# An attention and feed-forward block: the k sum read from its PSUM bank, batch 1's kv product behind batch 0's output products, and a later first clip of W2

## The chip, the cores and the metric

One Trainium2 chip, all 8 cores, the same program on each with its own two sequences (called batch 0 and batch 1 below). The metric is the device time of the slowest core in microseconds, as the median of several runs. Engines are named TensorE (PE in the profile), VectorE (DVE), ScalarE (ACT), GpSimd (POOL) and SyncE (SP, which here only starts transfers).

## The reference

x has the shape 16 x 512 x 256, fp32, so each core has two sequences of 512 rows. With 16 heads of 16 columns:

```python
q, k, v = proj(Wq, bq), proj(Wk, bk), proj(Wv, bv)          # x @ W.T + b, per head
q_kern = exp(q - max over the head); k_kern = exp(k - max over the head)
kv = einsum('bhsd,bhse->bhde', k_kern, v)
k_sum = sum(k_kern over rows)
y = einsum('bhqd,bhde->bhqe', q_kern, kv) / (einsum('bhqd,bhd->bhq', q_kern, k_sum) + 1e-6)
x1 = layernorm(x + y @ Wo.T + bo)
W1q, W2q = clip(round(W / (mean|W| + 1e-5)), -1, 1)
out = layernorm(x1 + relu(x1 @ W1q.T + b1) @ W2q.T + b2)
```

## The kernel before

A sequence is four tiles (j) of 128 rows; its 256 columns are two halves (c, or h for heads). PSUM has eight banks of 512 fp32 columns, all in one tensor `ps`. Each engine runs a list of steps written out by hand; the lists below are the order of work, and semaphores join them.

**Attention.** TensorE makes q and k of every tile. VectorE adds the bias and takes each head's maximum, GpSimd subtracts it (`qk_less_top`), ScalarE takes exp (`exp_tile`) into `qk_exp`. GpSimd adds up k over the tiles (`k_over_tiles`); a product with ones (`k_total`) then leaves the k sum in every partition, in columns 0 to 255 of bank KV[b]. ScalarE copies it to `k_sum` (`k_sum_out`), VectorE multiplies q by it and sums per head for the denominators, and divides q (`q_normalise`).

v isn't formed. G = x.T @ k (`g_half`, copied by `gt_out` to `gt`), and kv = Wv @ G (`kv_product`, into columns 256 to 511 of bank KV[b]). `kv_finish` on VectorE adds bv times the k sum and masks what lies outside the heads. M = kv @ Wo.T (`m_product`, copied out per half by `m_out`). The transposes of q (`q_transpose`, copied by `qt_out` per half) and M give the attention's output (`o_product(b, t)`, tiles 2t and 2t + 1). For each of its four products of a half bank the stationary operand is a tile of `q_t`, the moving one is `m`.

**First norm.** VectorE: `residual1(b, t)`, `statistics1(b, t)`; GpSimd: `rstd_1(b, t)`; then `normalise1`. Tiles 0, 1 of batch 1 are normalised by ScalarE, which needs `mean_shift1(1)` of VectorE first; all others by VectorE. x1 is transposed on TensorE (`x1_transpose`), copied out by ScalarE rounded (`x1_high`) and the rest by VectorE (`x1_low`).

**Feed-forward.** `ffn1(b, chunks)` makes eight chunks of 128 hidden columns per batch, hi parts before lo parts, chunks 0 and 1 together. Chunk n goes to one of four banks, so from n = 4 it waits until chunk n - 4 has left its bank: for odd chunks that is VectorE's `h_parts`, for even ones ScalarE's `hidden` (with `h_low` on GpSimd behind it). `ffn2(b, j)` then sums over the chunks.

**Weights.** ScalarE sums |W| (`sums`), then scales and rounds each half (`w_round(i, half)`) and clips it by Sign (`w_clip(i, half)`, i = 0 for W1, 1 for W2). Every clip adds one to `w_quant`. GpSimd multiplies b1 by W2's quantised rows (`b1_times_w2(half)`), and that waits for clip 3 + half:

```python
            def b1_times_w2(half):

                pool.wait_ge(s_w["consts"], 16)
                pool.wait_ge(w_quant, 3 + half)
```

GpSimd's list after the attention is `x_plus_bo(0)`, `x_plus_bo(1)`, `b1_negative`, a cast, `rstd_1(0, 0)`, `rstd_1(0, 1)`, `b1_times_w2(0)`, `rstd_1(1, 0)`, `rstd_1(1, 1)`, and then `h_low` of batch 0. VectorE's list from batch 1's first norm on is `residual1(1, 0)`, `statistics1(1, 0)`, `x1_low(0)`, `mean_shift1(1)`, `residual1(1, 1)`, `statistics1(1, 1)`, `h_parts(0, 1)`, `normalise1(1, 1)`, `h_parts(0, 3)`, `h_parts(0, 5)`, `x1_low(1)`, `h_parts(0, 7)`.

Of the kernel before, what the change touches and what calls it, by code (L numbers as in the profile page):

```python
# [9 lines left out]
ALU = mybir.AluOpType  # L10
ACT = mybir.ActivationFunctionType
AX_X = mybir.AxisListType.X

P = 128
# [9 lines left out]
def attention_ffn_block(nc, x, lead_q, lead_k, lead_second, rest_second, x_second, w1_t, w2_t, wvo_t, consts, bo_b2, out):  # L24
# [4 lines left out]
    NJ = S // P  # L29
# [5 lines left out]
    with ExitStack() as ctx:  # L35
        def sb(name, shape, dt=F32):
            return ctx.enter_context(nc.sbuf_tensor(name, shape, dt))

        def per_batch(name, shape, dt=F32):
            return [sb(f"{name}{b}", shape, dt) for b in range(NB)]  # L40

        def sem(name):
            return ctx.enter_context(nc.semaphore(name))
# [36 lines left out]
        xs = per_batch("xs", [P, NJ, D])  # L80
        qk_exp = per_batch("qk_exp", [P, NJ, 2 * D])
        gt = per_batch("gt", [P, ND, D])
        k_sum = per_batch("k_sum", [P, D])
        kv_raw = per_batch("kv_raw", [P, D])
        kv_t = per_batch("kv_t", [P, D])
        m = per_batch("m", [P, ND, D])
# [10 lines left out]
        st2 = [stats[:, (NB + b) * NJ:(NB + b + 1) * NJ, :] for b in range(NB)]  # L97
        mv1 = per_batch("mv1", [P, NJ, 2])
        rstd1 = per_batch("rstd1", [P, NJ])
        shift1 = sb("shift1", [P, 2])  # L100
        mv2 = per_batch("mv2", [P, NJ, 2])
        rstd2 = per_batch("rstd2", [P, NJ])
        shift2 = per_batch("shift2", [P, NJ])
# [44 lines left out]
        exp_done = sem("exp_done")  # L148
        k_tok_ready = sem("k_tok_ready")
        ksum_done = sem("ksum_done")  # L150
        ksum_ready = sem("ksum_ready")
        g_done = sem("g_done")
        gt_ready = sem("gt_ready")
        q_times_ksum = sem("q_times_ksum")
# [98 lines left out]
        def _(pe):  # L253
            def mm(dst, lhs, rhs, start, stop):
                return nc.tensor.matmul(dst, lhs, rhs, start=start, stop=stop)  # L255
# [27 lines left out]
            def g_half(b, c):  # L283

                pe.wait_ge(s_x[b], 16)
                for j in range(NJ):
                    if c == 0:
                        pe.wait_ge(exp_done, NJ * b + j + 1)
                    last = mm(ps[:, G[b], c * D:(c + 1) * D], xs[b][:, j, c * P:(c + 1) * P],
                              qk_exp[b][:, j, D:2 * D], j == 0, j == NJ - 1)  # L290
                last.then_inc(g_done, 1)

            def kv_product(b):

                pe.wait_ge(gt_ready, b + 1)
                pe.wait_ge(ksum_ready, b + 1)

                if b == 1:
                    pe.wait_ge(w_scaled, 1)
                pe.wait_ge(s_w["wvo"], 16)  # L300
                for h in range(ND):
                    for c in range(ND):
                        last = mm(ps[:, KV[b], D + h * P:D + (h + 1) * P], wvo[:, 0, c, h * P:(h + 1) * P],
                                  gt[b][:, c, h * P:(h + 1) * P], c == 0, c == ND - 1)
                last.then_inc(kv_done, 1)

            def m_product(b):

                pe.wait_ge(kv_ready, b + 1)
                for h in range(ND):  # L310
                    mm(ps[:, M[b][h], 0:D], kv_t[b][:, h * P:(h + 1) * P], wvo[:, 1, h, :], True, True).then_inc(m_done, 1)
# [10 lines left out]

            def o_product(b, t):

                for j in (2 * t, 2 * t + 1):
                    for c in range(ND):
                        pe.wait_ge(m_ready, ND * b + c + 1)
                        pe.wait_ge(qt_ready, ND * b + c + 1)
                        last = mm(ps[:, O[b][t], (j % 2) * D:(j % 2 + 1) * D],
                                  q_t[b][:, c, j * P:(j + 1) * P], m[b][:, c, :], c == 0, c == ND - 1)  # L330
                last.then_inc(o_done, 1)

            def second_weight_total():
                pe.wait_ge(w_abs, 2)
                pe.wait_ge(qk_added, NB * NJ)
                mm(ps[:, GAMMA, 0:1], ones[:, :], wsum[:, :], True, True).then_inc(w_total, 1)

            def x1_transpose(b):

                for j in range(NJ):  # L340
                    if b == 0:
                        pe.wait_ge(x1_ready[0], j + 1)
                    elif j < 2:
                        pe.wait_ge(x1_ready[1], j + 1)
                    else:
                        pe.wait_ge(x1_ready[0], NJ + j - 1)
                    for c in range(ND):
                        last = nc.tensor.transpose(ps[:, XT[b][c], j * P:(j + 1) * P],  # L348
                                                   xs[b][:, j, c * P:(c + 1) * P], ident)
                        if j == NJ - 1:  # L350
                            last.then_inc(x1t_done, 1)
# [76 lines left out]
            k_total(1)  # L428
            kv_product(0)
            g_half(1, 1)  # L430
            second_weight_total()
            q_transpose(0)
            m_product(0)
            kv_product(1)
            o_product(0, 0)
            o_product(0, 1)
            q_transpose(1)
            m_product(1)
            o_product(1, 0)
# [18 lines left out]
        def _(act):  # L458
# [24 lines left out]
                act.wait_ge(w_rounded, 2 * i + half + 1)  # L483
                nc.scalar.activation(w_part(wq, i, half), w_part(w, i, half), ACT.Sign, bias=rounder[:, 1:2]).then_inc(w_quant, 1)

            def k_sum_out(b):
                act.wait_ge(ksum_done, b + 1)
                if b == 1:

                    act.wait_ge(w_scaled, 1)  # L490
                nc.scalar.copy(k_sum[b][:, :], ps[:, KV[b], 0:D]).then_inc(ksum_ready, 1)

            def gt_out(b):
                act.wait_ge(g_done, ND * b + ND)
                nc.scalar.copy(gt[b][:, :, :], halves(ps[:, G[b], :])).then_inc(gt_ready, 1)

            def m_out(b):
                for h in range(ND):
                    act.wait_ge(m_done, ND * b + h + 1)
                    nc.scalar.copy(m[b][:, h, :], ps[:, M[b][h], 0:D]).then_inc(m_ready, 1)  # L500

            def qt_out(b):
                for c in range(ND):
                    act.wait_ge(qt_done, ND * b + c + 1)
                    nc.scalar.copy(q_t[b][:, c, :], ps[:, QT[b][c], :]).then_inc(qt_ready, 1)

            def normalise1(b):

                act.wait_ge(shift1_done, 1)
                for j in range(2):  # L510
                    nc.scalar.activation(xs[b][:, j, :], xs[b][:, j, :], ACT.Identity, scale=rstd1[b][:, j:j + 1],
                                         bias=shift1[:, j:j + 1]).then_inc(x1_ready[1], 1)

            def x1_high(b):
                for c in range(ND):
# [21 lines left out]
                exp_tile(0, j)  # L537
            exp_tile(1, 0)
            exp_tile(1, 1)
            k_sum_out(0)  # L540
            exp_tile(1, 2)
            sums(0)
            exp_tile(1, 3)
            gt_out(0)
            sums(1)
            k_sum_out(1)
            w_round(0, 0)
            w_clip(0, 0)
            gt_out(1)
            qt_out(0)  # L550
            m_out(0)
            w_round(0, 1)
            w_clip(0, 1)
            w_round(1, 0)
            qt_out(1)
            m_out(1)
            w_clip(1, 0)
            x1_high(0)
            w_round(1, 1)
            hidden(0, 0)  # L560
            normalise1(1)
# [13 lines left out]
        def _(dve):  # L575
# [13 lines left out]
                qk_top(b, j)  # L589

            def q_by_k_sum(b):
                dve.wait_ge(ksum_ready, b + 1)
                nc.vector.tensor_tensor(qk_sum[:, :, :], qk_exp[b][:, :, 0:D],
                                        k_sum[b][:, :].unsqueeze(1).to_broadcast([P, NJ, D]),
                                        ALU.mult).then_inc(q_times_ksum, 1)

            def denominators(b):
# [19 lines left out]
            def kv_finish(b):  # L617

                dve.wait_ge(kv_done, b + 1)
                if b == 0:  # L620
                    dve.wait_ge(s_w["consts"], 16)
                for h in range(ND):
                    d = slice(h * P, (h + 1) * P)
                    nc.vector.scalar_tensor_tensor(kv_raw[b][:, d], k_sum[b][:, d], bv_col[:, h:h + 1],
                                                   ps[:, KV[b], D + h * P:D + (h + 1) * P], ALU.mult, ALU.add).then_inc(kv_biased, 1)
                dve.wait_ge(kv_biased, ND * b + ND)
                nc.vector.tensor_tensor(heads(kv_t[b][:, :]), heads(kv_raw[b][:, :]),
                                        mask.unsqueeze(2).to_broadcast([P, HEADS, HD]), ALU.mult).then_inc(kv_ready, 1)

# [29 lines left out]
            def mean_shift1(b):  # L659

                dve.wait_ge(rstd1_done, 2 * b + 1)
                nc.vector.scalar_tensor_tensor(shift1[:, :], mv1[b][:, 0:2, 0], -1.0, rstd1[b][:, 0:2], ALU.mult,
                                               ALU.mult).then_inc(shift1_done, 1)

            def normalise1(b, t):
# [53 lines left out]
            den_reciprocals(0)  # L719
            q_normalise(0)  # L720
            weight_scale(0)
            kv_finish(0)
            q_by_k_sum(1)
            denominators(1)
            den_reciprocals(1)
            weight_scale(1)
            q_normalise(1)
            kv_finish(1)
            residual1(0, 0)
            statistics1(0, 0)  # L730
            residual1(0, 1)
            statistics1(0, 1)
            normalise1(0, 0)
            normalise1(0, 1)
            residual1(1, 0)
            statistics1(1, 0)
# [20 lines left out]
        def _(pool):  # L757
# [87 lines left out]
            k_over_tiles(0, 1)  # L845
            qk_less_top(0, 3)
            k_over_tiles(0, 2)
            qk_less_top(1, 0)
            k_over_tiles(0, 3)
            qk_less_top(1, 1)  # L850
            qk_less_top(1, 2)
            qk_less_top(1, 3)
# [66 lines left out]
```

## Time and profile before

| | us |
|---|---|
| median of 3 runs (lowest to highest) | 88.17 (88.12 to 88.18) |
| the profiled execution's own time | 88.84 |
| its span, the slowest core's (all cores) | 87.0 (85.1 to 87.0) |
| TensorE busy in the span | 81.2 (93%) |
| GpSimd, VectorE, ScalarE busy | 44.5, 55.4, 41.8 |

The span runs from the first to the last instruction of a core. Busy time is an engine's own; what sets the end is read from the chain of waits and from the time lines of the engines. Almost every product carries line 255, the helper `mm`, so products are told apart by their operands and by time.

### The profile page before, as it was taken

To read this page: it belongs to the slowest core of one execution; us is meant where nothing else is said; L and a number is where in the kernel's file an instruction comes from. 1 tells how busy PE (TensorE), PEld (TensorE's weight loads), DVE (VectorE), ACT (ScalarE), POOL (GpSimd) and SP (SyncE) were. 2 spreads that over 40 slices of the span, in tenths; PEclk is the share of its full clock that TensorE was granted. 3 is DMA by queue.
4 is the path that set the end of the run, shared out by engine and by line. 5 is a ranking of instruction groups with operands and counts; after the bars stand their busy time and mean duration, and the time that the engine had idled before them with its cause. 6 is when DMAs were issued, how large, how long until landed. Compare 5 with 4: busy or idle time off the path is not lost.

```text
span 87.0 us, 1130 instructions; the slowest of 8 cores (85.1 to 87.0 us)
## 1 busy us (share of the span) xinstructions
PE 81.2 (93%) x382; PEld 67.8 (78%) x382; DVE 55.4 (64%) x115; ACT 41.8 (48%) x62; POOL 44.5 (51%) x64
## 2 busy tenths in 40 slices
PE   6998999999999999999999999999999999999900
PEld 6985246666888989888688888888889999999800
DVE  0000099966999499968769898966786029545560
ACT  5000005334878888964827596888660000732220
POOL 2000037999599208003473358379509999843320
PEclk9999888888888888888888888888888888888888
DMA  1989999996100591930000000000001999016111
GB/s 33 279 179 284 361 234 288 365 406 218 43 0 0 82 165 23 174 46 4 0 0 0 0 8 0 0 4 0 0 0 23 171 166 134 0 68 234 60 60 60
DMA packets 4854, 9.07 MB, mean 104 GB/s; under 512 B 368, under 2 KB 3056, under 8 KB 4848
## 3 DMA queue, kind: packets, MB, share of 16 engines
q1 hardware_dynamic: 2736, 6.90, 24.9%
q0 software_dynamic: 2112, 2.10, 16.7%
q8 instruction: 3, 0.05, 0.3%
q14 instruction: 3, 0.02, 0.1%
HBM read 5.85 MB, written 1.05 MB: 79 GB/s over the span
## 4 chain that ended last, share of the span: by engine, by line
PE 80%; DMA 10%; issue 2%; DVE 2%; SPq 1%; POOL 1%; POOLq 1%; DVEq 0%
PE ps L255 75%; DMA rest_sb<-rest_second 10%; PE ps L319 2%; PE ps L348 2%; SPq L224 1%; POOLq L35 1%; POOL rstd L826 1%; DVE stats L701 1%; DVE xs L699 1%; DVE xs L709 0%; POOL shift L831 0%; DVE mv L703 0%; DVEq L698 0%
## 5 line engine op out<-in xcount | busy, mean ns | idle before, releaser
L255 PE MATMUL ps<-w2q,h_lo 128*128 128x256 f32 x64 | 17.1, 305 | 0.0
L255 PE MATMUL ps<-w2q,h_hi 128*128 128x256 f32 x64 | 17.1, 305 | 0.0
L760 POOL TENSOR_TENSOR qk_pre<-qk_pre,qk_max 128x512 f32<-128x512 f32 x8 | 9.4, 1176 | 12.7 <-DVE qk_max L585 12.7
L255 PEld LDWEIGHTS ps<-w2q,h_hi 128*128 128x128 f32 x64 | 14.1, 221 | 0.0
L255 PEld LDWEIGHTS ps<-w2q,h_lo 128*128 128x128 f32 x64 | 14.1, 221 | 0.0
L580 DVE TENSOR_TENSOR qk_pre<-ps,rest_sb 128x512 f32<-128x512 f32 x8 | 5.5, 686 | 12.1 <-PE ps L255 12.1
L793 POOL TENSOR_TENSOR h_lo<-qk_pre,h_hi 128x512 fp32r<-128x512 f32 x8 | 11.2, 1804 | 3.3 <-ACT qk_pre L528 3.3
L462 ACT ACTIVATE qk_exp<-qk_pre 128x512 f32<-128x512 f32 x8 | 5.1, 631 | 16.1 <-POOL qk_pre L760 16.1
L255 PE MATMUL ps<-x_hi,w1q 128*128 128x512 f32 x32 | 11.1, 443 | 0.0
L255 PE MATMUL ps<-x_lo,w1q 128*128 128x512 f32 x32 | 10.8, 433 | 0.0
L533 ACT ACTIVATE xs<-xs,shift,rstd 128x256 f32<-128x256 f32 x7 | 4.2, 602 | 13.6 <-POOL shift L831 13.6
L255 PE MATMUL ps<-m,q_t 128*128 128x256 f32 x32 | 9.0, 440 | 0.0
L255 PE MATMUL ps<-qk_exp,xs 128*128 128x256 f32 x32 | 8.8, 436 | 0.0
L255 PE MATMUL ps<-lead_sb,xt_second 128*128 128x256 f32 (+1 forms) x24 | 8.6, 524 | 0.0
L699 DVE TENSOR_TENSOR xs<-ps,xs 128x256 f32<-128x256 f32 x8 | 3.3, 413 | 8.1 <-DMA xs<-bo_b_rows 4.2
L255 PEld LDWEIGHTS ps<-x_lo,w1q 128*128 128x128 f32 x32 | 7.0, 218 | 1.4
L255 PEld LDWEIGHTS ps<-qk_exp,xs 128*128 128x128 f32 x32 | 7.0, 222 | 1.2
L255 PEld LDWEIGHTS ps<-m,q_t 128*128 128x128 f32 x32 | 6.7, 222 | 1.6 <-ACT m L500 0.6
L685 DVE TENSOR_SCALAR h_hi<-ps,b_neg 128x512 fp32r<-128x512 f32 x8 | 6.0, 749 | 3.0 <-PE ps L255 3.0
L788 POOL TENSOR_TENSOR rstd<-mv,minus_half 128x2 f32<-128x2 f32 x4 | 2.9, 722 | 9.7 <-DVE mv L657 9.7
L255 PEld LDWEIGHTS ps<-x_hi,w1q 128*128 128x128 f32 x32 | 6.8, 219 | 1.2
L255 PEld LDWEIGHTS ps<-lead_sb,xt_second 128*128 128x128 f32 x24 | 5.3, 223 | 3.1 <-issue 2.4
(82 smaller groups left out, 144.8 us busy)
## 6 DMA issues: line engine op xcount, KB each, us to landing
w<-w_t SPq DMA_DIRECT2D x4, 512.0 KB, 12.7
xs<-bo_b_rows POOLq DMA_DIRECT2D x4, 512.0 KB, 5.8
xs<-x SPq DMA_DIRECT2D x2, 512.0 KB, 12.5
xt_second<-x_second SPq DMA_DIRECT2D x1, 512.0 KB, 9.4
wvo<-wvo_t SPq DMA_DIRECT2D x1, 512.0 KB, 13.3
out<-xs SPq DMA_DIRECT2D x1, 512.0 KB, 3.0
out<-xs SPq DMA_DIRECT2D x4, 128.0 KB, 1.8
lead_sb<-lead_second SPq DMA_DIRECT2D x1, 384.0 KB, 6.9
```

Of the source, the lines that this page charges most:

```text
L35: with ExitStack() as ctx:
L255: return nc.tensor.matmul(dst, lhs, rhs, start=start, stop=stop)
L319: last = nc.tensor.transpose(ps[:, QT[b][c], j * P:(j + 1) * P], qk_exp[b][:, j, c * P:(c + 1) * P], ident)
L348: last = nc.tensor.transpose(ps[:, XT[b][c], j * P:(j + 1) * P], xs[b][:, j, c * P:(c + 1) * P], ident)
L462: nc.scalar.activation(qk_exp[b][:, j, :], qk_pre[:, j, :], ACT.Exp).then_inc(exp_done, 1)
L533: nc.scalar.activation(xs[b][:, j, :], xs[b][:, j, :], ACT.Identity, scale=rstd2[b][:, j:j + 1], bias=shift2[b][:, j:j + 1]).then_inc(res_ ...
L580: nc.vector.tensor_tensor(qk_pre[:, j, :], ps[:, QK[b][j], :], bqk_rows, ALU.add).then_inc(qk_added, 1)
L685: nc.vector.tensor_scalar(h_hi[b][:, f, :], bank, low, None, ALU.max).then_inc(hhi_kept, 1)
L699: nc.vector.tensor_tensor(xs[b][:, j, :], ps[:, F2[j], 0:D], xs[b][:, j, :], ALU.add).then_inc(r2_done, 1)
L760: nc.gpsimd.tensor_tensor(heads(qk_pre[:, j, :]), heads(qk_pre[:, j, :]), qk_max[:, j, :].unsqueeze(2).to_broadcast([P, 2 * HEADS, HD]), A ...
L788: nc.gpsimd.tensor_tensor(rstd1[b][:, pair], mv1[b][:, pair, 1], minus_half[:, pair], ALU.pow).then_inc(rstd1_done, 1)
L793: nc.gpsimd.tensor_tensor(h_lo[b][:, f, :], h_full[:, i % NH, :], h_hi[b][:, f, :].bitcast(F32), ALU.subtract).then_inc(hlo_ready[0], 1)
```

## The change

The k sum isn't copied any more: VectorE multiplies q by it from the bank, and ScalarE then makes bv times it (`bv_times_k_sum`, two activations of 128 columns), which `kv_finish` adds in one instruction. `o_product` runs over c outside and j inside. TensorE's order: M and the q transposes of batch 0 directly behind G of batch 1, and `kv_product(1)` behind both output products of batch 0. ScalarE normalises tiles 0, 1 of batch 0 too. In ScalarE's list the clips of W1 and the copies change places, and W2's first clip stands behind `x1_high(0)`. GpSimd takes `k_over_tiles(0, 3)` ahead of `qk_less_top(1, 0)`.

```diff
@@ TensorE
             def kv_product(b):
                 pe.wait_ge(gt_ready, b + 1)
-                pe.wait_ge(ksum_ready, b + 1)
+                pe.wait_ge(bv_k_sum, ND * b + ND)
...
             def o_product(b, t):
-                for j in (2 * t, 2 * t + 1):
-                    for c in range(ND):
-                        pe.wait_ge(m_ready, ND * b + c + 1)
-                        pe.wait_ge(qt_ready, ND * b + c + 1)
-                        last = mm(ps[:, O[b][t], (j % 2) * D:(j % 2 + 1) * D],
-                                  q_t[b][:, c, j * P:(j + 1) * P], m[b][:, c, :], c == 0, c == ND - 1)
+                for c in range(ND):
+                    pe.wait_ge(m_ready, ND * b + c + 1)
+                    pe.wait_ge(qt_ready, ND * b + c + 1)
+                    for j in (2 * t, 2 * t + 1):
+                        last = mm(ps[:, O[b][t], (j % 2) * D:(j % 2 + 1) * D], q_t[b][:, c, j * P:(j + 1) * P],
+                                  m[b][:, c, :], c == 0 and j % 2 == 0, c == ND - 1 and j % 2 == 1)
...
             g_half(1, 1)
+            m_product(0)
+            q_transpose(0)
             second_weight_total()
-            q_transpose(0)
-            m_product(0)
-            kv_product(1)
             o_product(0, 0)
             o_product(0, 1)
+            kv_product(1)
             q_transpose(1)
             m_product(1)
@@ ScalarE
-            def k_sum_out(b):
-                act.wait_ge(ksum_done, b + 1)
-                if b == 1:
-                    act.wait_ge(w_scaled, 1)
-                nc.scalar.copy(k_sum[b][:, :], ps[:, KV[b], 0:D]).then_inc(ksum_ready, 1)
+            def bv_times_k_sum(b):
+                act.wait_ge(s_w["consts"], 16)
+                act.wait_ge(q_times_ksum, b + 1)
+                for h in range(ND):
+                    d = slice(h * P, (h + 1) * P)
+                    nc.scalar.activation(bv_sum[b][:, d], ps[:, KV[b], d], ACT.Identity,
+                                         scale=bv_col[:, h:h + 1]).then_inc(bv_k_sum, 1)
...
-            k_sum_out(0)
             exp_tile(1, 2)
+            bv_times_k_sum(0)
+            exp_tile(1, 3)
             sums(0)
-            exp_tile(1, 3)
             gt_out(0)
             sums(1)
-            k_sum_out(1)
+            bv_times_k_sum(1)
+            gt_out(1)
+            for h in range(ND):
+                m_out(0, h)
+            for c in range(ND):
+                qt_out(0, c)
             w_round(0, 0)
             w_clip(0, 0)
-            gt_out(1)
-            qt_out(0)
-            m_out(0)
             w_round(0, 1)
             w_clip(0, 1)
+            for c in range(ND):
+                qt_out(1, c)
+                m_out(1, c)
+            normalise1(0)
             w_round(1, 0)
-            qt_out(1)
-            m_out(1)
+            x1_high(0)
             w_clip(1, 0)
-            x1_high(0)
             w_round(1, 1)
             hidden(0, 0)
             normalise1(1)
@@ VectorE
             def q_by_k_sum(b):
-                dve.wait_ge(ksum_ready, b + 1)
+                dve.wait_ge(ksum_done, b + 1)
                 nc.vector.tensor_tensor(qk_sum[:, :, :], qk_exp[b][:, :, 0:D],
-                                        k_sum[b][:, :].unsqueeze(1).to_broadcast([P, NJ, D]),
+                                        ps[:, KV[b], 0:D].unsqueeze(1).to_broadcast([P, NJ, D]),
...
             def kv_finish(b):
                 dve.wait_ge(kv_done, b + 1)
+                dve.wait_ge(bv_k_sum, ND * b + ND)
+                nc.vector.tensor_tensor(kv_raw[b][:, :], ps[:, KV[b], D:2 * D], bv_sum[b][:, :], ALU.add).then_inc(kv_biased, 1)
...
-                for h in range(ND):
-                    d = slice(h * P, (h + 1) * P)
-                    nc.vector.scalar_tensor_tensor(kv_raw[b][:, d], k_sum[b][:, d], bv_col[:, h:h + 1],
-                                                   ps[:, KV[b], D + h * P:D + (h + 1) * P], ALU.mult, ALU.add).then_inc(kv_biased, 1)
...
             weight_scale(0)
+            q_by_k_sum(1)
             kv_finish(0)
-            q_by_k_sum(1)
             denominators(1)
             den_reciprocals(1)
             weight_scale(1)
             q_normalise(1)
-            kv_finish(1)
             residual1(0, 0)
             statistics1(0, 0)
             residual1(0, 1)
+            kv_finish(1)
             statistics1(0, 1)
-            normalise1(0, 0)
+            mean_shift1(0)
             normalise1(0, 1)
@@ GpSimd
             k_over_tiles(0, 2)
+            k_over_tiles(0, 3)
             qk_less_top(1, 0)
-            k_over_tiles(0, 3)
             qk_less_top(1, 1)
```

`x1_transpose` waits accordingly, tiles 0, 1 of either batch for ScalarE and tiles 2, 3 for VectorE; `shift1` is one tile per batch.

## Rows read from the trace of the kernel before

**Rows 1.** The chain of waits: start us, us, what; core 5.

```profile
10.79 21.45 PE ps L255 x74
...
54.62 25.73 PE ps L255 x154
```

**Rows 2.** One stretch: us, busy time of each engine, TensorE's clock, DMA share.

```profile
39.50:44.00 4.50, 4.50 (x22) 3.51 (x21) 3.03 (x9) 2.84 (x5) 2.12 (x3) 0.81 0.01 2
```

**Rows 3.** TensorE's time line: start us, us, operation, passes.

```profile
28.23 0.70 PE L255 MATMUL ps<-k_tok,ones 128*128 128x257 f32 x2
...
35.30 4.38 PE L255 MATMUL ps<-m,q_t 128*128 128x256 f32 x16
39.51 1.23 PE L319 MATMUL ps<-const_cols,qk_exp 128*128 128x128 f32 x8
40.56 1.23 PE L255 MATMUL ps<-wvo,kv_t 128*128 128x256 f32 x4
41.72 2.39 PE L255 MATMUL ps<-m,q_t 128*128 128x256 f32 x8
43.94 1.22 PE L348 MATMUL ps<-const_cols,xs 128*128 128x128 f32 x8
...
52.34 0.69 PE L255 MATMUL ps<-x_hi,w1q 128*128 128x512 f32 x2
```

**Rows 4.** TensorE's weight loads, with the idle time before and what ended it.

```profile
41.72 0.34 PEld L255 LDWEIGHTS ps<-m,q_t 128*128 128x128 f32 x2 [0.41 <-ACT m L500]
42.24 1.39 PEld L255 LDWEIGHTS ps<-m,q_t 128*128 128x128 f32 x6 [0.18 <-ACT m L500]
```

**Rows 5.** ScalarE's time line.

```profile
22.94 1.90 ACT L469 ACTIVATE w1q<-w 128x2048 fp32r<-128x2048 f32 x1
25.11 0.63 ACT L462 ACTIVATE qk_exp<-qk_pre 128x512 f32<-128x512 f32 x1 [0.18 <-POOL qk_pre L760]
...
40.24 1.11 ACT L505 COPY q_t<-ps 128x512 f32<-128x512 f32 x2 [1.91 <-PE ps L319]
40.77 0.59 ACT L505 COPY q_t<-ps 128x512 f32<-128x512 f32 x1
41.82 0.37 ACT L500 COPY m<-ps 128x256 f32<-128x256 f32 x1 [0.15 <-PE ps L255]
42.09 1.15 ACT L484 ACTIVATE w2q<-w,rounder 128x1024 fp32r<-128x1024 f32 x1
45.07 1.07 ACT L517 CAST x_hi<-ps 128x512 fp32r<-128x512 f32 x2 [1.83 <-PE ps L348]
...
50.03 1.08 ACT L511 ACTIVATE xs<-xs,shift,rstd 128x256 f32<-128x256 f32 x2
```

**Rows 6.** VectorE's time line.

```profile
22.95 1.21 DVE L593 TENSOR_TENSOR qk_sum<-qk_exp,k_sum 128x1024 f32<-128x1024 f32 x1
...
30.68 0.42 DVE L627 TENSOR_TENSOR kv_t<-kv_raw,const_cols 128x256 f32<-128x256 f32 x1
...
47.08 0.15 DVE L662 SCALAR_TENSOR_TENSOR shift<-mv,rstd 128x2 f32<-128x2 f32 x1
47.37 0.69 DVE L647 TENSOR_TENSOR xs<-ps,xs 128x512 f32<-128x512 f32 x1
...
48.84 0.32 DVE L657 BATCH_NORM_AGGREGATE mv<-stats 128x2 f32<-128x9 f32 x2
...
50.26 0.75 DVE L687 SCALAR_TENSOR_TENSOR h_lo<-ps,b_neg,h_hi 128x512 fp32r<-128x512 f32 x1
```

**Rows 7.** GpSimd's time line.

```profile
23.11 1.97 POOL L760 TENSOR_TENSOR qk_pre<-qk_pre,qk_max 128x512 f32<-128x512 f32 x1 [1.03 <-DVE qk_max L585]
...
43.38 1.04 POOL L809 TENSOR_TENSOR b1w_two<-w2q,const_cols 128x512 f32<-128x512 f32 x1 [0.96 <-ACT w2q L484]
44.50 0.73 POOL L812 TENSOR_TENSOR b1w<-b1w_two 128x256 f32<-128x256 f32 x1
46.07 0.70 POOL L788 TENSOR_TENSOR rstd<-mv,minus_half 128x2 f32<-128x2 f32 x1 [0.84 <-DVE mv L657]
```

More of the change, by code:

```diff
@@ L82, in attention_ffn_block @@
         gt = per_batch("gt", [P, ND, D])
-        k_sum = per_batch("k_sum", [P, D])
+        bv_sum = per_batch("bv_sum", [P, D])
         kv_raw = per_batch("kv_raw", [P, D])
@@ L99, in attention_ffn_block @@
         rstd1 = per_batch("rstd1", [P, NJ])
-        shift1 = sb("shift1", [P, 2])
+        shift1 = per_batch("shift1", [P, 2])
         mv2 = per_batch("mv2", [P, NJ, 2])
@@ L150, in attention_ffn_block @@
         ksum_done = sem("ksum_done")
-        ksum_ready = sem("ksum_ready")
+        bv_k_sum = sem("bv_k_sum")
         g_done = sem("g_done")
@@ L340, in x1_transpose @@
                 for j in range(NJ):
[L341 to L346, printed above, removed]
+                    pe.wait_ge(x1_ready[1 - j // 2], 2 * b + j % 2 + 1)
                     for c in range(ND):
@@ L495, in gt_out, with m_out, qt_out @@
                 nc.scalar.copy(gt[b][:, :, :], halves(ps[:, G[b], :])).then_inc(gt_ready, 1)
-            def m_out(b):
-                for h in range(ND):
[L499 to L505, printed above, removed]
+            def m_out(b, h):
+                act.wait_ge(m_done, ND * b + h + 1)
+                nc.scalar.copy(m[b][:, h, :], ps[:, M[b][h], 0:D]).then_inc(m_ready, 1)
+            def qt_out(b, c):
+                act.wait_ge(qt_done, ND * b + c + 1)
+                nc.scalar.copy(q_t[b][:, c, :], ps[:, QT[b][c], :]).then_inc(qt_ready, 1)
             def normalise1(b):
-                act.wait_ge(shift1_done, 1)
+                act.wait_ge(shift1_done, b + 1)
                 for j in range(2):
                     nc.scalar.activation(xs[b][:, j, :], xs[b][:, j, :], ACT.Identity, scale=rstd1[b][:, j:j + 1],
-                                         bias=shift1[:, j:j + 1]).then_inc(x1_ready[1], 1)
+                                         bias=shift1[b][:, j:j + 1]).then_inc(x1_ready[1], 1)
             def x1_high(b):
@@ L619, in kv_finish @@
                 dve.wait_ge(kv_done, b + 1)
+                dve.wait_ge(bv_k_sum, ND * b + ND)
+                nc.vector.tensor_tensor(kv_raw[b][:, :], ps[:, KV[b], D:2 * D], bv_sum[b][:, :], ALU.add).then_inc(kv_biased, 1)
                 if b == 0:
                     dve.wait_ge(s_w["consts"], 16)
-                for h in range(ND):
-                    d = slice(h * P, (h + 1) * P)
-                    nc.vector.scalar_tensor_tensor(kv_raw[b][:, d], k_sum[b][:, d], bv_col[:, h:h + 1],
-                                                   ps[:, KV[b], D + h * P:D + (h + 1) * P], ALU.mult, ALU.add).then_inc(kv_biased, 1)
-                dve.wait_ge(kv_biased, ND * b + ND)
+                dve.wait_ge(kv_biased, b + 1)
                 nc.vector.tensor_tensor(heads(kv_t[b][:, :]), heads(kv_raw[b][:, :]),
@@ L661, in mean_shift1 @@
                 dve.wait_ge(rstd1_done, 2 * b + 1)
-                nc.vector.scalar_tensor_tensor(shift1[:, :], mv1[b][:, 0:2, 0], -1.0, rstd1[b][:, 0:2], ALU.mult,
+                nc.vector.scalar_tensor_tensor(shift1[b][:, :], mv1[b][:, 0:2, 0], -1.0, rstd1[b][:, 0:2], ALU.mult,
                                                ALU.mult).then_inc(shift1_done, 1)
```

## The prediction

> **What bounds the kernel now.** I read the chain of work that ended last first. From 10.79 us it is TensorE alone in nine pieces that join, up to 80.34, where the layer norm's tail begins; the first of 21.45 us and the last of 25.73 us are shown [rows 1]. So only TensorE's own idle time can be won, and any new idle time is paid in full. The stretches show its clock: 0.81 of full speed (2.4 GHz level) with the engine busy for 4.50 of 4.50 us [rows 2].
>
> Next, TensorE's time line, for pitches [rows 3]: eight passes over 256 columns take 2.10 us (16 of them, 35.30 to 39.51, take 4.21), so a pass of 256 takes 0.2625 and one of 128 half of it. Each fp32 product is two passes. A block of eight transposes, a product M (four passes of 256) and a chunk's hi or lo share of f0, f1 are each 1.05. From one row to the next everything is dense except at one place: M of batch 1 starts at 40.56 and takes 1.05, to 41.61, and O(1,0), eight passes, should end at 43.71, yet the transposes of x1 start at 43.94. That 0.23 us is all the idle time there is to win. The weight loads show its cause [rows 4]: each waits for ScalarE's copy of m. The copy at 41.82 ends at 42.19 [rows 5], the load starts 0.05 later, and the products (six passes before 43.94) begin at 42.365, which is 0.175 after the copy. I use "ready plus 0.17" for every stalled product below. In the other direction, ScalarE starts a copy 0.21 after the last pass (39.51 + 0.525 = 40.03 to 40.24) and VectorE's residual starts 0.28 after it (47.09 to 47.37) [rows 3, 5, 6].
>
> **The change, early part: hidden.** The k sum is no longer copied; VectorE multiplies q from the bank. Its 1.21 us over 1024 elements [rows 6] has 1.21 as its lower bound and twice the residual's 0.69 (512 elements from a bank), 1.38, as its upper; I take 1.23, near the lower, as the fixed part isn't paid twice. ScalarE now makes bv times k sum in two 128-column activations behind that product. No row has this form; below is the 256-column copy of 0.37 halved, above it 0.41 each (an exp over 512 columns takes 0.63, a copy over 512 takes 0.59 and over 256 0.37, so 384 columns fewer leave 0.30, and 0.1 is my allowance for the scale operand). I take 0.7 for both. ScalarE: the product ends at 22.95 + 1.23 = 24.18, the two activations run to 24.95, exp(1,3) to 25.5, the sum over W1 (1.90, and 0.1 allowed for the read of its total) to between 27.4 and 27.65, where before it began at 22.94. k_total(1) needs it and starts at 28.23, with its weights 0.26 earlier: 0.3 to 0.5 us of cover [rows 3, 5]. gt of batch 0 follows with 0.59, to 28.0 to 28.25, for the product at 28.76: cover 0.35 to 0.6. So nothing is paid, but if the cover were gone each 0.1 us would cost 0.1.
>
> GpSimd's last subtraction took 1.97 us beside VectorE's product of two SBUF operands [rows 6, 7]. ScalarE waited for it with exp(1,3), 25.11; with the bank as an operand it may take as little as the product of b1 with W2 over the same 512 columns, 1.04, which is the 0.25 us between my two ends. The Trainium skill (SBUF — State Buffer, Who interferes with whom) says that a VectorE instruction with two SBUF inputs holds off a GpSimd one that reads SBUF, and that one with at most one SBUF input does not. By that rule, the trace agrees for before, and the earlier end (27.4) would hold; without it the later. The sum is the same by both.
>
> VectorE then multiplies for batch 1 ahead of kv_finish(0): k_total(1) ends at 28.76, the weight scale and its reciprocal follow 0.21 later and take some 0.3, so it runs 29.25 to 30.48, add 0.41 (the mask's 0.42 is over as many columns and bounds it from one side, the residual's 0.69 over twice as many from the other), mask 0.42, to 31.26, where before the mask ended at 31.10 [rows 6]. M of batch 0 moves from 33.18 to 31.93 and so needs its weights' kv by 31.76: 0.5 us of cover.
>
> **Middle part: three small stalls.** (a) G of batch 1 ends at 31.93 (28.23, and 0.53, 1.06, 2.11 for k_total, kv(0) and the rest of G). M(0) then runs to 32.98, the q transposes to 34.03, the weight total (one column; about 0.17, inside the stall, so its size doesn't matter) to 34.20. O(0,0) needs q_t half 0: its transposes end at 33.50, copy from 33.71 to 34.30 (0.59), product at 34.47. The products of batch 0 end 4.20 later, at 38.67, and kv(1) (eight passes of 128, 1.05) at 39.72, against 39.51 before, where kv(1) had already run ahead of O: +0.21. (b) The batch 1 transposes cover 39.72 to 40.77. Before, VectorE had finished kv of batch 1 long before; now kv_finish(1) starts when the product ends: 39.72 + 0.22 (between ScalarE's 0.21 and the residual's 0.28), add 0.41, 0.03 between the two, mask 0.42: 40.80, M(1) at 40.97: +0.20. (c) M(1): m half 0 is copied (0.37) from 41.71 to 42.08, so O(1,0) starts at 42.25 instead of 42.02: the same 0.23 as before. The new order, c outside j, makes one stall of the two, and m half 1, queued behind q_t half 1, is ready at 42.9, needed at 43.14. So O(1,0) ends at 44.35, against 43.94: **+0.41 us**. Bounds: -0.23 if every cover held, +0.6 if each latency is 0.06 longer.
>
> The normalisation of tiles 0, 1 moved to ScalarE costs nothing: its two activations (1.08 for such a pair at 50.03 [rows 5]) run from 42.85 to 43.9 and the transposes need the second tile by 44.45. VectorE's two go to 43.3.
>
> **Late part: the clip.** W2's first clip (42.09, 1.15 us) was ahead of x1_high(0) and ended at 43.24; GpSimd's product of b1 with W2 began at 43.38 and its add ended at 45.23 [rows 5, 7]. Both stand in GpSimd's queue ahead of rstd_1(1,0), which started at 46.07 because of VectorE's statistics. The clip now waits behind x1_high(0), and GpSimd's queue keeps its order. Count from X, the end of the x1 transposes of batch 0 (before: 44.99). x1_high starts at X + 0.08 and takes 1.07; the clip ends at X + 2.23; product and add 1.85 with 0.14 ahead: X + 4.22; rstd (0.70): X + 4.85. What waits is mean_shift1(1) on VectorE, and behind it residual1(1,1), statistics, and the first h_parts. Mean shift: X + 5.03. Residual to the end of statistics takes 1.79 (47.37 to 49.16): X + 6.8. h_parts 1.53 (two of 0.75, the second from 50.26 to 51.01), overlapped by 0.08: X + 8.24 [rows 6, 7]. Chunk 5 of batch 0 reuses chunk 1's bank and waits for exactly this. TensorE reaches it after O(1,1) 2.10, chunks 0, 1 2.10, chunks 2, 3, 4 3.15: X + 7.35, as 52.34 is in the trace of before [rows 3]. It could start at X + 8.41: **+1.06 us**. Before it had 1.16 of cover there (51.01 + 0.17 against 52.34). Bounds: 0.8 to 1.4, by 0.25 of either sign in a chain of nine steps whose durations are rows; its start follows the transposes, so losses ahead of it neither hide nor raise it.
>
> Next in line, x1_low(1) ends near 58.7 where its product needs it at 59.1; h_parts(0,7) ends near 60.2, needed at 61.1; the x1 transposes of batch 1 need normalise1(1,1) at 54.6 and have until 55.2. Covered, but by 0.4 us and little more, and from there all is as before, shifted. b1 through W2's second half follows the second clip, shifted alike.
>
> **Sum**: 0.41 + 1.06 = +1.47 us. The profiled execution took 88.84 us, with 87.0 of span; it becomes 90.3. The median of the runs, 88.17, is 0.67 below that one, so I forecast 88.17 + 1.47 = 89.64 us.
>
> **Rivals.** A, my forecast: both losses, 89.1 to 90.2: 0.76. B, the clip is hidden: the wait on GpSimd's queue comes before chunk 5 is due (it would take 1.06 us off the chain; no step of it is that uncertain), leaving the middle part: 88.17 + 0.41 = 88.6: 0.07. C, the middle is right as intended and only the clip costs: 88.17 - 0.23 + 1.06 = 89.0: 0.05. D, the cascade goes on: the covers of 0.4 behind chunk 5, or the early ones, are spent, and another 0.4 to 0.8 is added: 90.3: 0.07. E, the other side, faster: the GpSimd queue is free of W2 in time, and the order of M, transposes and kv closes the gap before O(1,0), which needs m and q_t to be copied before TensorE comes: 88.17 - 0.23 = 87.94: 0.02. It is decided where q_t half 0 is ready 0.17 before 34.20 and rstd_1(1,0) starts by X + 3.0. F, both cancel or nothing moves: 88.2: 0.03.
>
> **Numbers.** A difference under 0.2% (0.18 us) can't be told from none. Faster 0.02, same 0.04 (F and the edge of B), slower 0.94. Range: A with C and most of D, and the lower part toward B: 88.8 to 90.3.
>
> **What would show it.** TensorE idle before chunk 5 of batch 0 by about 1 us, released by VectorE's h_lo; rstd of (1,0) started near 50 us, behind the b1 product at 48; VectorE idle some 2.5 us before the mean shift; TensorE waits of about 0.2 before O(0,0), M(1) and O(1,0). Wrong, if the product of b1 with W2 runs before 45 us, or if the chain of waits still shows TensorE without a break from 10.8 to 80.

## The result and the profile after

The changed kernel takes 90.31 us (median of 9 runs, 90.09 to 90.49), the kernel before beside it 88.47 us: a ratio of 1.0191, 95% interval 1.0154 to 1.0228, which on 88.17 us is 1.68 us (1.36 to 2.01). The forecast was 89.64 us, +1.47.

The chain of waits is no longer TensorE alone from 10.8 us on. This is its middle in the changed kernel (start us, us, what); where [rows 1] had one unbroken run of products, it now leaves TensorE at the copies of x1 and comes back 8 us later:

```profile
44.07 0.93 PE ps L345 x7
...
45.51 0.59 ACT x_hi L514
46.10 1.06 ACT w2q L481
...
47.29 1.05 POOL b1w_two L808
...
48.41 0.73 POOL b1w L811
49.14 0.67 POOL rstd L787
...
49.91 0.70 DVE xs L646
...
50.71 0.76 DVE stats L653 x2
...
51.61 0.73 DVE h_hi L684
...
52.37 0.76 DVE h_lo L686
...
53.17 1.34 PE ps L255 x4
```

That is the forecast's late part link by link. The transposes of x1 end at X = 44.95 here; product of b1 with W2 at X + 2.34 (forecast 2.37), rstd at X + 4.15 (forecast 4.15), end of h_lo at X + 8.17 (forecast 8.24).

TensorE's weight loads (with the idle time before each and what ended it) list every wait of the changed kernel behind G. Before there were two, both for m [rows 4]:

```profile
33.87 4.02 PEld L255 LDWEIGHTS ps<-m,q_t 128*128 128x128 f32 x16 [0.16 <-issue]
...
40.40 0.87 PEld L255 LDWEIGHTS ps<-wvo,kv_t 128*128 128x128 f32 x4 [0.20 <-DVE kv_t L626]
41.68 1.92 PEld L255 LDWEIGHTS ps<-m,q_t 128*128 128x128 f32 x8 [0.41 <-ACT m L498]
...
53.17 0.34 PEld L255 LDWEIGHTS ps<-x_hi,w1q 128*128 128x128 f32 x2 [1.17 <-DVE h_lo L686]
...
55.18 0.21 PEld L345 LDWEIGHTS ps<-const_cols,xs 128*128 128x128 f32 x2 [0.17 <-DVE xs L668]
...
56.63 0.34 PEld L255 LDWEIGHTS ps<-x_hi,w1q 128*128 128x128 f32 x2 [0.38 <-DVE h_lo L686]
...
59.27 0.60 PEld L255 LDWEIGHTS ps<-x_lo,w1q 128*128 128x128 f32 x3 [0.39 <-DVE x_lo L674]
```

The first four are forecast (the first, before O(0,0), is for q_t: the copy of its first half ends at 33.76); the last three I had called covered. TensorE's time line prices them (start us, us, operation, passes), in the changed kernel:

```profile
27.69 0.70 PE L255 MATMUL ps<-k_tok,ones 128*128 128x257 f32 x2
...
33.90 4.46 PE L255 MATMUL ps<-m,q_t 128*128 128x256 f32 x16
38.19 1.24 PE L255 MATMUL ps<-gt,wvo 128*128 128x128 f32 x8
39.26 1.23 PE L320 MATMUL ps<-const_cols,qk_exp 128*128 128x128 f32 x8
...
43.90 1.23 PE L345 MATMUL ps<-const_cols,xs 128*128 128x128 f32 x8
...
54.34 1.33 PE L345 MATMUL ps<-const_cols,xs 128*128 128x128 f32 x8
...
58.85 1.50 PE L255 MATMUL ps<-x_lo,w1q 128*128 128x512 f32 x4
60.18 0.69 PE L255 MATMUL ps<-x_hi,w1q 128*128 128x512 f32 x2
```

and in the kernel before, behind those of [rows 3]:

```profile
53.40 1.22 PE L348 MATMUL ps<-const_cols,xs 128*128 128x128 f32 x8
...
57.60 1.22 PE L255 MATMUL ps<-x_lo,w1q 128*128 128x512 f32 x4
58.65 0.69 PE L255 MATMUL ps<-x_hi,w1q 128*128 128x512 f32 x2
```

Counted from k_total(1), the x1 transposes of batch 0 start after 16.21 us, where they started after 15.71 (43.94 less 28.23, [rows 3]): the middle part costs 0.50. From there to the transposes of batch 1 it is 10.44, where 9.46 (53.40 less 43.94) stood before: chunk 5 costs 0.98. From there to chunk 2 of batch 1 it is 5.84 against 5.25 (58.65 less 53.40): 0.59 more behind chunk 5. Together 2.07 us, the same on every core: up to the first x_lo products of batch 1 all eight took 29.36 or 29.37 us before and 31.16 or 31.17 after, and the last wait of 0.28 lies behind that. The two profiled executions moved by less, from 88.84 to 90.36 us, because the slowest core of before had begun late (its k_total(1) at 28.23, the others' at 26.32 to 28.13; after, 27.04 to 27.69). That the medians, 1.84 us apart, fall short of 2.07 for the same reason is likely but not shown, as the other executions have no trace.

The last three waits have one origin, in VectorE's and GpSimd's time lines of the changed kernel:

```profile
42.06 0.73 DVE L668 TENSOR_SCALAR xs<-xs,mv,rstd 128x256 f32<-128x256 f32 x2 [0.78 <-POOL rstd L787]
...
53.03 2.10 DVE L668 TENSOR_SCALAR xs<-xs,mv,rstd 128x256 f32<-128x256 f32 x2
...
57.94 1.28 DVE L674 TENSOR_TENSOR x_lo<-ps,x_hi 128x512 fp32r<-128x512 f32 x2
```

```profile
51.77 0.69 POOL L787 TENSOR_TENSOR rstd<-mv,minus_half 128x2 f32<-128x2 f32 x1 [1.97 <-DVE mv L656]
52.42 3.85 POOL L792 TENSOR_TENSOR h_lo<-qk_pre,h_hi 128x512 fp32r<-128x512 f32 x3
```

normalise1(1,1), two tiles (53.03), took 2.10 us, as GpSimd ran three h_low back to back across it: two were waiting when its rstd was done, and the third was ready before they ended. The pair of batch 0 (42.06) took 0.73 with GpSimd idle. In the kernel before normalise1(1,1) took 1.05, with one h_low beside it:

```profile
50.93 1.05 DVE L669 TENSOR_SCALAR xs<-xs,mv,rstd 128x256 f32<-128x256 f32 x2
```

### The profile page after: what moved, and what is told of

Same layout as the page of the kernel before. It is cut to its first block, busy times and chain, and to the rows that moved or that the text cites. A ratio compares the mean times of both kernels' runs of the same rounds, so it can differ in the third digit from the quotient of the medians.

```text
span 88.6 us, 1126 instructions; the slowest of 8 cores (87.9 to 88.6 us)
## 1 busy us (share of the span) xinstructions
PE 82.3 (93%) x382; PEld 68.0 (77%) x382; DVE 54.1 (61%) x112; ACT 43.1 (49%) x66; POOL 43.5 (49%) x64
## 3 DMA queue, kind: packets, MB, share of 16 engines
HBM read 5.85 MB, written 1.05 MB: 78 GB/s over the span
## 4 chain that ended last, share of the span: by engine, by line
PE 82%; DVE 5%; POOL 4%; issue 3%; ACT 2%; POOLq 1%; DVEq 0%; ACTq 0%
PE ps L255 77%; PE ps L320 2%; PE ps L345 2%; ACT w2q L481 1%; POOL b1w_two L808 1%; DVE h_lo L686 1%; DVE stats L653 1%; ACT x_hi L514 1%; DVE h_hi L684 1%; POOL b1w L811 1%; DVE xs L646 1%; POOL rstd L787 1%; POOLq L35 1%; POOL rstd L825 1%; DVE stats L700 0%
## 5 line engine op out<-in xcount | busy, mean ns | idle before, releaser
L759 POOL TENSOR_TENSOR qk_pre<-qk_pre,qk_max 128x512 f32<-128x512 f32 x8 | 8.4, 1057 | 11.9 <-DVE qk_max L586 11.9
L825 POOL TENSOR_TENSOR rstd<-mv,minus_half 128x1 f32<-128x1 f32 x8 | 5.1, 633 | 4.6 <-DVE mv L702 4.6
L522 ACT ACTIVATE h_hi<-ps,const_cols 128x512 fp32r<-128x512 f32 x8 | 5.5, 686 | 3.7 <-PE ps L255 3.6
```

The costliest lines, as they stand in the source:

```text
L522: nc.scalar.activation(h_hi[b][:, f, :], bank, ACT.Relu, bias=bias)
L759: nc.gpsimd.tensor_tensor(heads(qk_pre[:, j, :]), heads(qk_pre[:, j, :]), qk_max[:, j, :].unsqueeze(2).to_broadcast([P, 2 * HEADS, HD]), A ...
L825: nc.gpsimd.tensor_tensor(rstd2[b][:, j:j + 1], mv2[b][:, j, 1:2], minus_half[:, 0:1], ALU.pow).then_inc(rstd2_done, 1)
```

## Experiments

The executions differ in the clock that TensorE is granted, by chip and by pairs of cores: about 0.81 of full speed from 10 us on, or 1.00 (both of the 2.4 GHz level), a few changing on the way, and a run's time is its slowest core's. So a ratio compares runs whose slowest cores had one clock, and where there are too few of these, rows of cores of one clock are compared. In the result above every execution whose clock is on record had 0.81.

**The changed kernel again.**

> The changed kernel itself, beside its variants on the same chip. Both theories: 1.8 us slower than before (1.3 to 2.3), with TensorE idle about 0.5 us up to the x1 transposes of batch 0, 0.95 at chunk 5 of batch 0 and 0.6 from there to chunk 2 of batch 1.

82.84 us against 79.30, ratio 1.048 (1.039 to 1.057): this chip gave the full clock. The loss, 3.5 us, is about twice as large, and the 1.8 expected holds for 0.81 only. TensorE needs 6.3 us from X to chunk 5 instead of 7.35, while the chain through the other engines keeps its length, so chunk 5's weights came 2.20 us late instead of 1.17, and one of the eight cores then fell to the 1.2 GHz level. This is that core's row of stretches (us, busy time of each engine, clock), after TensorE had been busy for 0.58 us of 2.30:

```profile
46.00:48.30 2.30, 0.58 (x3) 0.15 (x1) 2.27 (x7) 2.30 (x5) 1.35 (x2) 1.00 0.00 0
...
49.30:51.30 2.00, 2.00 (x10) 1.73 (x9) 1.97 (x3) 0.00 (x0) 2.00 (x2) 0.50 0.03 8
```

**GpSimd's queue.** Is it the queue, or is ScalarE itself late?

```diff
-            b1_times_w2(0)
             rstd_1(1, 0)
+            b1_times_w2(0)
             rstd_1(1, 1)
```

> The changed kernel, W2's first clip as late as there, but GpSimd takes the product of b1 with W2 behind rstd_1(1,0) instead of ahead of it. Theory: the late loss is GpSimd's queue alone, so rstd_1(1,0) starts near 46.1 us, chunk 5 and all behind it have cover again, and 0.4 to 0.5 us of the middle part is left: 0.3 to 0.6 slower than before. Rival (ScalarE itself is what is late, as its copies, hidden and normalisation stand behind the clip): the late loss of about 1.5 us stays, 1.5 to 2 slower than before.

78.96 us against 79.30, ratio 0.997 (0.994 to 1.000), and 0.998 (0.993 to 1.003) in a second set (whose medians, 84.56 and 79.21, mix the clocks, as the ratio does not). The clip is as late as in the changed kernel and all of its loss is gone; the rival falls. GpSimd's time line shows the two steps in their new order, before chunk 5 is due:

```profile
41.45 0.69 POOL L787 TENSOR_TENSOR rstd<-mv,minus_half 128x2 f32<-128x2 f32 x1 [3.50 <-DVE mv L656]
42.55 1.04 POOL L808 TENSOR_TENSOR b1w_two<-w2q,const_cols 128x512 f32<-128x512 f32 x1 [0.41 <-ACT w2q L481]
```

My 0.3 to 0.6 slower did not show at this clock. The middle part costs there too (0.64 from k_total(1) to the x1 transposes: 13.99 against 13.35 on full-clock cores), but the rest gives it back: the transposes of batch 0 no longer wait for VectorE, as ScalarE normalises half of the tiles, and 0.31 us is won from there to those of batch 1 (8.09 against 8.40). What is left of the 0.64, and a little more, is won ahead of k_total(1) (see the early part below).

At 0.81 the late loss is gone too. In the second set the slowest cores of five runs had that clock, and these took 88.01 to 88.52 us, beside 87.59 to 88.49 for five such runs of the kernel before.

**The clip alone, in the kernel before.**

```diff
-            w_clip(1, 0)
             x1_high(0)
+            w_clip(1, 0)
```

> The kernel before with one edit, W2's first clip behind x1_high(0). Theory: the late loss alone, chunk 5 about 0.95 us late and another 0.3 to 0.6 behind it, 1.2 to 1.6 slower than before. Rival (the new order of TensorE is what costs, the clip is hidden): within 0.2 of before.

82.80 us against 79.30, ratio 1.048 (1.040 to 1.055): as large a loss as the changed kernel's on the same chip (1.048), from one swapped line. (In the changed kernel the middle part's 0.64 is added at this clock, and about as much is won ahead of k_total(1).) Its weight loads:

```profile
49.12 0.30 PEld L255 LDWEIGHTS ps<-x_hi,w1q 128*128 128x128 f32 x2 [2.19 <-DVE h_lo L687]
51.15 0.20 PEld L348 LDWEIGHTS ps<-const_cols,xs 128*128 128x128 f32 x2 [0.41 <-DVE xs L669]
52.60 0.30 PEld L255 LDWEIGHTS ps<-x_hi,w1q 128*128 128x128 f32 x2 [0.51 <-DVE h_lo L687]
54.04 0.30 PEld L255 LDWEIGHTS ps<-x_hi,w1q 128*128 128x128 f32 x2 [0.23 <-DVE h_lo L687]
```

Three of its eight cores, 4 to 6, show the x1 transposes of batch 1 at 1.85 to 1.91 us instead of 1.04, and a granted clock of 0.50 there, the 1.2 GHz level. The sizes I gave were for the 0.81 clock and are too small here.

**The cascade behind chunk 5.**

```diff
+            pool.wait_ge(x1_ready[0], 4)
             for f in range(0, NF, 2):
                 h_low(0, f)
```

> The changed kernel, GpSimd waiting with h_low of batch 0 until VectorE has normalised the last tile of batch 1. Theory: the cascade behind chunk 5 (0.6 us) is VectorE's normalise1(1,1) held up by GpSimd's backlog of h_low, 2.10 us for two instructions; without it they take about 0.75, the waits before chunk 7 and before x_lo's products go, chunk 5's 0.95 stays: 0.4 to 0.6 faster than the changed kernel. Rival (VectorE's own backlog after the late h_parts makes the cascade): both waits stay, within 0.15 of the changed kernel.

82.31 us against 79.30, ratio 1.040 (1.033 to 1.047), 0.5 us less than the changed kernel's 82.84; the intervals overlap. So it was run again:

> GpSimd's h_low held back until the last tile is normalised, wanted at the 0.81 clock. Theory: VectorE's pair there goes from 2.10 to about 0.75 us, the waits behind chunk 5 go (0.6 us), its own 0.95 stays: 1.2 to 1.5 us slower than before instead of 1.8. Rival (VectorE's backlog, not GpSimd, makes the cascade): still 1.7 to 2.0 slower, with TensorE's waits before chunk 7 and x_lo in the trace.

89.59 us (89.29 to 90.26) against 88.16, +1.43, the slowest cores at 0.81; 1.2 to 1.5 was expected. One of these, VectorE and then the only wait of TensorE from chunk 5 on:

```profile
52.76 0.73 DVE L668 TENSOR_SCALAR xs<-xs,mv,rstd 128x256 f32<-128x256 f32 x2
```

```profile
52.90 0.34 PEld L255 LDWEIGHTS ps<-x_hi,w1q 128*128 128x128 f32 x2 [1.17 <-DVE h_lo L686]
```

From k_total(1) to chunk 2 of batch 1 this core takes 31.90 us (27.42 to 59.32), the changed kernel 32.49: the 0.59 is all back, and chunk 5's wait is unchanged at 1.17. The cascade is GpSimd's backlog holding up VectorE, not VectorE's own. Each of VectorE's two had to let an h_low of some 1.3 us end: in the changed kernel the second ran from 53.76 to 55.13, the second h_low from 53.65 to 54.98. This agrees with what the Trainium skill (SBUF — State Buffer, Who interferes with whom) says of the port pair that the two engines share: a tensor-scalar with its operands in SBUF can take both of VectorE's ports, and whoever issues first holds the shared pair for the whole instruction. The prediction drew on the same section for the product of two SBUF operands and restated it without this case, although normalise1 is such a tensor-scalar.

**The clip ahead of x1_high(0).**

```diff
-            x1_high(0)
             w_clip(1, 0)
+            x1_high(0)
```

> The changed kernel with W2's first clip back ahead of x1_high(0), GpSimd's queue as in the changed kernel. Theory: the clip then ends 1.1 us sooner against the transposes of x1, and by the sum of this case chunk 5 loses its 0.95 at the 0.81 clock; at the full clock, where it lost 2.2, some 1.0 is left. x1_high comes 0.6 later and costs at most 0.3 before x_lo. Rival (the clip's place is not the cause): no faster than the changed kernel.

Its six runs (84.3 to 89.0 us) had slowest cores of several clocks and give no ratio. Its cores do: at full clock (core 0) chunk 5's weights wait 0.81 us instead of 2.20, while those of x_hi's products wait 0.46 and 0.24 us, as x1_high is later; at 0.81 (core 5) chunk 5 has no wait at all, only the first x_lo of batch 1 (0.38). From the x1 transposes of batch 0 to those of batch 1 that is 9.46 us at 0.81, as in the kernel before (10.44 in the changed one), and 9.31 against 10.16 at full clock. The clip's place decides, as forecast, but what it costs as a run wasn't measured.

**TensorE's order.** In the variant with GpSimd's queue mended, kv(1) goes back ahead of O, in TensorE's list and then in VectorE's:

```diff
             second_weight_total()
+            kv_product(1)
             o_product(0, 0)
             o_product(0, 1)
-            kv_product(1)
```

```diff
+            kv_finish(1)
             residual1(0, 0)
             statistics1(0, 0)
             residual1(0, 1)
-            kv_finish(1)
```

> The variant with GpSimd's product of b1 and W2 behind rstd_1(1,0), again, as the base of the two after it. Theory: within 0.5 us of before, with TensorE's waits before O(0,0), M(1) and O(1,0) in its trace and none at chunk 5.

> The same with kv_product(1) back ahead of both output products of batch 0, and kv_finish(1) back ahead of residual1(0,0). Theory: the wait for q_t before O(0,0) is then covered by kv(1), and that for kv_t before M(1) goes, so 0.4 us less than the base (0.3 to 0.5); O(1,0) still waits 0.4 for m. Rival (those waits only move on to the wait for m before O(1,0), which would grow by as much): within 0.15 of the base.

77.90 us against 79.21: ratio 0.986 (0.983 to 0.990), and the base 0.998 (0.993 to 1.003) beside it: 0.9 us less than the base, more than the 0.3 to 0.5 expected. Both waits are gone from the trace and the one for m is unchanged (0.43), so they didn't move on. From k_total(1) to the x1 transposes it takes 13.28 us, the base 13.99. That is 0.71; the other 0.2 is inside the intervals of the two ratios.

Then M of batch 1 between the halves of its q transposes, in TensorE's list and in ScalarE's:

```diff
-            q_transpose(1)
+            q_transpose(1, (0,))
             m_product(1)
+            q_transpose(1, (1,))
```

```diff
-            for c in range(ND):
-                qt_out(1, c)
-                m_out(1, c)
+            qt_out(1, 0)
+            m_out(1, 0)
+            m_out(1, 1)
+            qt_out(1, 1)
```

> The same again, with M of batch 1 between the two halves of its q transposes, and ScalarE copying q_t half 0, m, m, q_t half 1. Theory: O(1,0), c outside, then finds m half 0 and q_t half 0 ready; 0.2 to 0.4 less than the run before, so 0.3 to 0.7 faster than the kernel before the change. Rival (q_t half 1 now comes late and takes the wait's place): the same as the run before it.

77.97 us against 79.21, ratio 0.984 (0.981 to 0.988): the wait for m falls from 0.43 to 0.15, and against the run before it the gain (0.986 to 0.984) is inside the intervals. Both variants beat the kernel before at the full clock by 1.2 to 1.3 us, more than the 0.3 to 0.7 expected. Since TensorE is fuller at the other clock, once more:

> The fastest variant once more, wanted at the 0.81 clock, where the first one ran at the full clock. Theory: at 0.81 only the 0.23 us before O(1,0) is there to win, as TensorE waits nowhere else, so 0.1 to 0.3 us faster than before (ratio 0.997 to 0.999); at the full clock 1.2 again (0.984). Rival (its order wins by itself, whatever the clock): about 1.2% faster at 0.81 too.

88.15 us (87.31 to 88.79) against 88.16 with one of those eleven at 79.04; no ratio, as the clocks were mixed. The slowest cores at 0.81 need 15.55 us from k_total(1) to the x1 transposes (26.89 to 42.44), 15.71 before: 0.16 us, which the spread of the runs hides. The rival falls.

**The early part, and the kernel before at the full clock.**

> The kernel before itself, one look, for its trace at the clock that this chip grants. If that is the full clock: TensorE waits about 1 us each before k_total(0) and k_total(1), which at the 0.81 clock it didn't, and about 0.5 before O(1,0); nothing at chunk 5 (its cover of 1.16 at 0.81 falls, as TensorE needs 1.2 us less up to there, to about zero).

88.31 us. In the profiled execution cores 6 and 7 kept the full clock (spans of 76.8 and 76.1 us), the others 0.81 (84.6 to 86.3). Core 7's weight loads show what the full clock uncovers, as expected but for the last of them; on core 3, at 0.81, only the two waits for m of [rows 4] are there:

```profile
18.31 0.30 PEld L255 LDWEIGHTS ps<-k_tok,ones 128*128 128x128 f32 x2 [1.02 <-POOL k_tok L770]
24.80 0.30 PEld L255 LDWEIGHTS ps<-k_tok,ones 128*128 128x128 f32 x2 [1.02 <-POOL k_tok L770]
36.31 1.59 PEld L255 LDWEIGHTS ps<-m,q_t 128*128 128x128 f32 x8 [0.54 <-ACT m L500]
39.02 0.20 PEld L348 LDWEIGHTS ps<-const_cols,xs 128*128 128x128 f32 x2 [0.30 <-DVE xs L669]
```

The early part alone (`bv_times_k_sum`, the product from the bank, `q_by_k_sum(1)` ahead of `kv_finish(0)`, GpSimd's swap, and in ScalarE's list):

```diff
             sums(1)
-            k_sum_out(1)
-            w_round(0, 0)
-            w_clip(0, 0)
+            bv_times_k_sum(1)
             gt_out(1)
             qt_out(0)
             m_out(0)
+            w_round(0, 0)
+            w_clip(0, 0)
             w_round(0, 1)
```

> The kernel before with the early part of the change alone: k sum read from the bank, bv times k sum on ScalarE, batch 1's product ahead of kv_finish(0), GpSimd's swap, ScalarE's copies ahead of W1's first round; TensorE's order, the normalisations and the clip as before. Theory: at the full clock it shortens the waits before k_total by 0.6 to 1.2 us together and so makes the kernel 0.5 to 1.2 us faster; at 0.81 nothing (within 0.15), as there TensorE had no such wait. Rival (the early part is hidden at either clock, and what the variants won came from the order of M, the transposes and O): within 0.2 of before at the full clock too.

88.44 us against 88.36, ratio 1.005 (1.000 to 1.010), at 0.81. The waits before k_total(1) did shrink on the full-clock cores (1.02 and 0.99 to 0.64 and 0.76), but this variant leaves W1's rounds and W2's first ahead of the copies of q_t of batch 1, and those now come late: O(1,0) waits 1.90 us at full clock, 0.67 at 0.81, as core 3 shows:

```profile
40.45 1.92 PEld L255 LDWEIGHTS ps<-m,q_t 128*128 128x128 f32 x8 [0.67 <-ACT m L502]
```

Core 3 needs 0.26 us more from k_total(0) to the x1 transposes than in the kernel before (22.81 against 22.55). So no run gives the early part's own worth at the full clock: the variant brought a wait of its own.

The traces give it up to k_total(1). From batch 1's first products of q and k (`ps<-lead_sb,xt_second`) to k_total(1), ten full-clock cores with the early part of before took 13.23 to 13.98 us, median 13.80 (cores 6 and 7 of the kernel before, and the eight of "The clip alone"). The two of this variant took 12.92 and 13.15, the eight of the changed kernel 12.94 to 13.40, median 12.95. So the early part wins some 0.6 to 0.9 us there at the full clock, and the rival falls for that stretch. From k_total(1) to the end of the span the two fastest variants take 50.75 to 50.97 us and the kernel before 51.25 and 51.30. Of their 1.2 us, then, the larger part is the early part's, and 0.3 to 0.5 is what comes behind it.

## Why the prediction was right, and where a step of it was not

- **TensorE sets the end, 0.23 us is all there is to win**: right at the 0.81 clock, on every core. The variant that closes that gap takes 0.16 less there at 0.81. It is a statement about that clock: at the full one TensorE waits at four places in the kernel before. That the result came from executions at 0.81, like the trace that was read, was luck: at the full clock the change costs 3.5 us, far outside the range.
- **Early part hidden**: right at 0.81. No wait of TensorE up to M(0). The product from the bank took 1.21 and 1.20 us (1.23 taken), the two activations together 0.62 (0.7 taken), and GpSimd's last subtraction fell from 1.97 [rows 7] to 1.06.
- **Middle part**: the three stalls are where they were forecast; 0.50 us measured, 0.41 forecast. (b) and (c) together are 0.21 against 0.20; (a), up to the end of kv(1), is 0.29 where I had 0.21, the term that was sized too small, partly as the weights began 0.11 after q_t's copy instead of 0.05.
- **Clip behind x1_high**: right in each link; 0.98 us measured, 1.06 forecast. The swap in GpSimd's queue shows that its order makes the loss, the swap in the kernel before that the clip alone brings it.
- **"Covered, but by 0.4 us and little more"**: this step was wrong. I gave normalise1(1,1) at most the 1.05 us it had before, and it took 2.10, because GpSimd, late by the same chain, ran three h_low back to back across it. That spent the cover of the transposes, of chunk 7 and of x_lo: 0.59 us. It is my rival D (0.4 to 0.8 more, given 0.07), which came true inside every core, while the sum of the medians looks like A.
- **Sum**: +1.47 forecast, 2.07 inside each core, 1.68 by the ratio (1.84 between the medians). The median is nearer to the forecast than the mechanism was: the 0.59 was left out, and part of it is offset by when the slowest cores begin, which no term of the sum is about.

## What to carry to other kernels

Before moving a step of one engine later, follow every queue that waits for it: here one swapped line delayed a step of no urgency on GpSimd, and what cost was the urgent one queued behind it. When a chain makes an engine late, price its backlog too, not only its own lateness: two engines that seldom met now run back to back against each other. And a kernel tuned at one TensorE clock has its covers measured at that clock; the same edit cost 1.9% at 0.81 and 4.8% at the full clock.

## What the runs showed of the hardware

- In one execution, pairs of cores had different clocks: spans of 76.1 us at 0.995 and 85.9 us at 0.834 of the same kernel.
- After about 1.8 us of idle TensorE at the full clock, one to three of eight cores went on at 0.50, for some 3 us, and the others stayed at 1.00; in the changed kernel's trace at 0.81, idle for 0.7 us at chunk 5, the core shown stayed at 0.81.
- A pair of VectorE's 128x256 normalisations took 0.73, 1.05, 1.18 or 2.10 us, by what GpSimd was running beside it.
